# Two side banks of a fused transformer kernel dealt out by kind of job, and transposes of two units joined in the even steps

### What does this kernel compute?

```python
h = _layernorm(x, axis=-1) * (1 + ca) + sa
x = x + ga * _L0_attn_ref(h, wq, wk, wv, wo, ...)   # grouped attention
...
q = _apply_rope(q, cos, sin); k = _apply_rope(k, cos, sin)
scores = einsum('bhqd,bhkd->bhqk', q, k) / sqrt(HD)
probs = softmax(where(causal, scores, min))
o = einsum('bhqk,bhkd->bhqd', probs, v) ... @ wo.T
...
x = x + gb * _L0_ffn_ref(h, ...)     # attention, 16 heads of 32
x = x + ga * _L1_attn_ref(h, ...)    # attention, 16 heads of 32, upper mask
x = x + gb * _L1_ffn_ref(h, ...)     # MLP with looked-up weights
```

### What was edited?

Bank 6 now takes q, the output products and two of the norm's transposes, bank 7 takes kv, the other two and all six transposes of queries and keys. The output products start at steps 18, 22, 26 and 30 and fill two steps each, in every iteration; the separate, earlier list for the last one is gone, and each gate comes two steps after the start of its product. The six transposes run in even steps from 18 on, queries ahead of keys. `LAG` goes from 4 to 5, and TensorE makes the transposes of units t - 5 and t - 4 both in the even step t, behind the scores; odd steps have none. The products with the values stay in their steps, and the eviction of a value group comes one step earlier.

```diff
@@ -145,8 +145,8 @@
             self.taken.append(self.taken[-1] + self.by_act(u))
         self.values_step = {}
         for g, (h, G, _, _) in enumerate(self.group):
-            for m in range(TT + 1):
-                self.values_step[self.step(self.end(g)) + self.LAG + 2 + m] = (g, m)
+            for m in range(TT):
+                self.values_step[self.step(self.end(g)) + self.LAG + 1 + m] = (g, m)
         self.nmax = c.sb("nmax", [P, self.SMALL])
         self.sums = c.sb("sums", [P, self.SMALL])
         self.rs = c.sb("rs", [P, self.SMALL])
@@ -211,13 +211,12 @@
     def values_at(self, t):
 
 
+        return self.values_step.get(t, (None, None))
+
+    def group_at(self, t):
+
         g, m = self.values_step.get(t, (None, None))
-        return (g, m) if g is not None and m < TT else (None, None)
-
-    def group_at(self, t):
-
-        g, m = self.values_step.get(t, (None, None))
-        return g if m == TT else None
+        return g if m == TT - 1 else None
 
 
     def pe_scores(self, pe, u, q, k):
@@ -766,7 +765,7 @@
     sel = c.sb("sel", [P, B])
 
     fl = Flow(c, bank, [(ITS, HC, HD, True, (1, 2, 3), 2), (B, MH, MD, True, (1, 3, 4), 3), (B, MH, MD, False, (1, 3, 4), 3)],
-              GAP, 4, pt, wt, consts)
+              GAP, 5, pt, wt, consts)
     res = Gated(c)
     lk = Lookup(c, *lookup, 0, idb, eq, lut_w)
     norm = NormFlow(c, None, ident, res.x, None, None, *next_norm, hh=hh, rows=B + NB)
@@ -810,28 +809,27 @@
     NPC = len(pieces)
 
 
-    SIDE = {6: (("q", 0), ("q", 1), ("q", 2), ("n", 0), ("q", 3), ("n", 2), ("o", 0), ("t", 1), ("t", 2), ("o", 2), ("t", 5)),
-            7: (("kv", 0), ("kv", 1), ("kv", 2), ("n", 1), ("kv", 3), ("n", 3), ("t", 0), ("o", 1), ("t", 3), ("t", 4), ("o", 3))}
-    O_AT, LAST_O_AT = (17, 21, 25, 29), (18, 20, 22, 24)
-    T_AT, N_AT = (19, 21, 23, 25, 27, 29), (11, 13, 15, 17)
-
-    def gqa_jobs(o_at):
+    SIDE = {6: (("q", 0), ("q", 1), ("q", 2), ("n", 0), ("q", 3), ("n", 2), ("o", 0), ("o", 1), ("o", 2), ("o", 3)),
+            7: (("kv", 0), ("kv", 1), ("kv", 2), ("n", 1), ("kv", 3), ("n", 3)) + tuple(("t", n) for n in range(NT))}
+    NQT = HC // 2
+    O_AT, T_AT, N_AT = (18, 22, 26, 30), (18, 20, 22, 24, 26, 28), (11, 13, 15, 17)
+
+    def gqa_jobs():
         at_step = {s: [] for s in range(STEPS)}
         for t in range(TT):
             for z in range(2):
                 at_step[4 * t + z] += [("q", t, 2 * z), ("q", t, 2 * z + 1)]
                 at_step[4 * t + 2 + z] += [("kv", t, 2 * z), ("kv", t, 2 * z + 1)]
-        for n, s in enumerate(o_at):
-            at_step[s] += [("o", n, 0)]
-            at_step[s + 1] += [("o", n, 1), ("o", n, 2)]
-            at_step[s + 2] += [("o", n, 3)]
+        for n, s in enumerate(O_AT):
+            for z in range(2):
+                at_step[s + z] += [("o", n, 2 * z), ("o", n, 2 * z + 1)]
         for n, s in enumerate(T_AT):
             at_step[s] += [("t", n, 0)]
         for n, s in enumerate(N_AT):
             at_step[s] += [("n", n, 0)]
         return at_step
 
-    AT, LAST_AT = gqa_jobs(O_AT), gqa_jobs(LAST_O_AT)
+    AT = gqa_jobs()
     ROPE_Q_AT, ROPE_KV_AT = (2, 6, 10, 14), (4, 8, 12, 16)
     ADD_Q_AT, ADD_K_AT = (3, 7, 11, 15), (5, 9, 13, 17)
     G_VAR_AT, G_POW_AT, G_RSTD_AT, G_XN_AT = 3, 3, 5, 6
@@ -845,7 +843,7 @@
     gates = {}
     for r in range(ITS - 1):
         for t in range(TT):
-            gates[STEPS * (r + 1) + ((20, 24, 28, 32) if r < ITS - 2 else (21, 23, 25, 27))[t]] = (r, t)
+            gates[STEPS * (r + 1) + O_AT[t] + 2] = (r, t)
 
     def target(it, kind):
 
@@ -1219,10 +1217,10 @@
                     return
                 act.wait_ge(s_tr, NT * i + n + 1)
                 src = bank[6 if ("t", n) in SIDE[6] else 7]
-                if n < GC:
-                    act.activation(kt[:, i % 2, n, :], src[:, :], ACT.Copy).then_inc(s_qt, 1)
+                if n >= NQT:
+                    act.activation(kt[:, i % 2, n - NQT, :], src[:, :], ACT.Copy).then_inc(s_qt, 1)
                 else:
-                    act.activation(qt[:, i % 2, n - GC, :], src[:, :], ACT.Copy, scale=HD ** -0.5).then_inc(s_qt, 1)
+                    act.activation(qt[:, i % 2, n, :], src[:, :], ACT.Copy, scale=HD ** -0.5).then_inc(s_qt, 1)
 
             def take(it, j):
                 kind, n = JOBS[j]
@@ -1484,7 +1482,7 @@
                 it, s = heads_at(step)
                 if step in gates:
                     r, t = gates[step]
-                    res.dve_gate(dve, r, t, bank[6 + t % 2])
+                    res.dve_gate(dve, r, t, bank[6])
                 if it is not None:
                     n, z = divmod(s - GATE_AT, PARTS)
                     if 0 <= n < TT and z == 0:
@@ -1697,12 +1695,12 @@
                         mm.then_inc(res.s_y, 1)
                 elif kind == "t":
                     if n == 0:
+                        pe.wait_ge(s_qadd, TT * (i + 1))
+                    if n == NQT:
                         pe.wait_ge(s_kadd, 2 * TT * (i + 1))
-                    if n == GC:
-                        pe.wait_ge(s_qadd, TT * (i + 1))
                     for t in range(TT):
-                        src = kn[:, t, n, :, :].rearrange("p d e -> p (d e)") if n < GC else \
-                            qn[:, t, (n - GC) * P:(n - GC + 1) * P]
+                        src = kn[:, t, n - NQT, :, :].rearrange("p d e -> p (d e)") if n >= NQT else \
+                            qn[:, t, n * P:(n + 1) * P]
                         mm = pe.transpose(bank[b][:, t * P:(t + 1) * P], src, ident[:, :])
                     mm.then_inc(s_tr, 1)
                 else:
@@ -1883,15 +1881,16 @@
                                  lambda hh: m_vsum[:, hh % MH * MD:(hh % MH + 1) * MD])
 
             def turn(step):
-                u = fl.unit_at(step - fl.LAG)
-                if u is not None:
-                    fl.pe_turn(pe, u)
+                for back in (fl.LAG, fl.LAG - 1):
+                    u = fl.unit_at(step - back)
+                    if u is not None:
+                        fl.pe_turn(pe, u)
 
             def side(step):
                 gi, gs = gqa_at(step)
                 it, s = heads_at(step)
                 if gi is not None:
-                    for kind, n, k in (LAST_AT if gi == ITS - 1 else AT)[gs]:
+                    for kind, n, k in AT[gs]:
                         gqa_side(gi, kind, n, k)
                     if gi == -1 and 0 <= gs - FIRST_T_AT < KT:
                         if gs == FIRST_T_AT:
@@ -1930,7 +1929,6 @@
                     side(step)
                 else:
                     side(step)
-                    turn(step)
                     values(step)
                     values(step + 1)
             for c in range(F_FILL, MLP + F_LAG):
```

### What did one profiled run look like?

The page is one execution under the profiler, slowest core; times in us unless marked ns, Lnnn a source line. Parts: engine busy times, 40 slices in busy tenths (PEclk is TensorE's granted clock), DMA queues, the critical chain, the costliest instruction groups (busy, mean ns, idle before and its releaser), DMA issues. The chain is left out here.

```text
span 2552.2 us, 43160 instructions
## 1 busy us (share of the span) xinstructions
PE 2378.0 (93%) x13984; PEld 1610.8 (63%) x13984; DVE 1763.5 (69%) x4221; ACT 1216.3 (48%) x3463; POOL 851.0 (33%) x1251
## 2 busy tenths in 40 slices
PE   5889999999999999987999999999999999999996
PEld 3556566666666666654666666666666665788885
DVE  5787878887787778787577877878687877312222
ACT  2354544444444444445366666676656656211111
POOL 2343434444444343332144444444343434000000
PEclk8999999999999999997999999999999998999998
DMA  9233221222232222113232122322212142701101
GB/s 347 92 117 101 100 84 63 88 75 100 84 108 73 78 84 84 63 55 125 92 112 81 59 92 82 114 80 80 89 41 100 57 172 92 276 34 71 37 17 37
DMA packets 101614, 238.34 MB, mean 93 GB/s; under 512 B 19689, under 2 KB 23785, under 8 KB 96785
## 3 DMA queue, kind: packets, MB, share of 16 engines
q1 hardware_dynamic: 101392, 235.60, 26.0%
HBM read 155.28 MB, written 80.30 MB: 92 GB/s over the span
## 5 line engine op out<-in xcount | busy, mean ns | idle before, releaser
L348 POOL TENSOR_SCALAR lay_w<-lay_w,lay_rs 128x128 f32<-128x128 f32 (+3 forms) x1024 | 696.3, 689 | 1254.8 <-DVE lay_rs L301 1254.0
L335 ACT ACTIVATE lay_w<-bank,lay_nmax 128x128 f32<-128x128 f32 (+3 forms) x1024 | 541.2, 529 | 824.4 <-DVE lay_nmax L288 817.0
L288 DVE TENSOR_REDUCE lay_nmax<-bank 128x1 f32<-128x128 f32 (+3 forms) x1024 | 493.1, 483 | 388.7 <-PE bank L238 385.6
L250 PE MATMUL bank<-all_ident,lay_w 128*128 128x128 f32 x2560 | 458.0, 278 | 13.8 <-ACT lay_pt L318 6.0
L649 DVE SCALAR_TENSOR_TENSOR lay_lut_w<-lay_eq,lay_lut,lay_lut_w 128x528 f32<-128x528 bf16 x480 | 419.2, 873 | 1.7
L318 ACT ACTIVATE lay_pt<-bank 128x128 f32<-128x128 f32 (+3 forms) x768 | 318.8, 415 | 76.6 <-PE bank L250 74.9
L250 PEld LDWEIGHTS bank<-all_ident,lay_w 128*128 128x128 f32 x2560 | 305.8, 143 | 56.3 <-issue 14.4
L1657 PE MATMUL bank<-lay_f_h,lay_f_w 128*128 128x512 f32 (+1 forms) x1056 | 255.2, 394 | 0.0
L1657 PE MATMUL bank<-lay_wo,lay_ot 128*128 128x512 f32 x768 | 211.7, 412 | 39.6 <-ACT lay_qt L1225 24.4
L234 PE MATMUL bank<-lay_m_kt,lay_m_qt 32*128 32x256 f32 (+3 forms) x1024 | 237.9, 485 | 6.1 <-ACT lay_w L335 5.6
L234 PE MATMUL bank<-lay_kt,lay_qt 64*128 64x128 f32 (+3 forms) x1024 | 224.2, 491 | 13.3 <-ACT lay_w L335 12.0
(11 more groups left out here) (157 smaller groups left out, 2987.7 us busy)
## 6 DMA issues: line engine op xcount, KB each, us to landing
h_work<-lay_hh SPq DMA_DIRECT2D x60, 512.0 KB, 3.0
lay_h<-h_work SPq DMA_DIRECT2D x15, 2048.0 KB, 8.1
x_work<-lay_x SPq DMA_DIRECT2D x24, 1024.0 KB, 4.7
lay_x<-x_work SPq DMA_DIRECT2D x24, 1024.0 KB, 6.1
w_work<-lay_lut_w SPq DMA_DIRECT2D x32, 528.0 KB, 3.1
lay_f_w<-w_work SPq DMA_DIRECT2D x11, 1536.0 KB, 11.8
lay_m_h<-h_work SPq DMA_DIRECT2D x8, 2048.0 KB, 8.0
lay_lut_w<-in_idx_dram SPq DMA_DIRECT2D x32, 264.0 KB, 2.9
```

The lines of the kernel that those rows point to most:

```text
L250: mm = pe.transpose(self.bank[self.TURNED[u % len(self.TURNED)]][:, to * P:(to + 1) * P], self.w[:, u % self.WR, m * P:(m + 1) * P], self. ...
L288: dve.tensor_reduce(self.nmax[:, u % self.SMALL:u % self.SMALL + 1], self.scores(u)[:, 0:n * P], AX, ALU.max, negate=True).then_inc(self.s ...
L335: act.activation(self.w[:, u % self.WR, 0:n * P], self.scores(u)[:, 0:n * P], ACT.Exp, bias=self.nmax[:, k:k + 1], accum_out=self.sums[:, ...
L348: pool.tensor_scalar(w, w, self.rs[:, k:k + 1], 1.0, ALU.mult, ALU.mult).then_inc(self.s_norm, 1)
```

### How fast was the old version?

| what | value |
|---|---|
| time, median of 3 runs (lowest to highest) | 2554.51 us (2551.62 to 2560.52) |
| the profiled execution's own time | 2554.26 us |
| its span | 2552.2 us |
| TensorE busy (share of the span) | 2378.0 us (93%) |
| VectorE, ScalarE, GpSimd busy | 1763.5, 1216.3, 851.0 us |
| granted TensorE clock, mean | 0.976 |
| TensorE busy from 364 to 1064 us, grouped stage | 658 of 700 us |
| TensorE busy from 1364 to 2164 us, 16-head stage | 778 of 800 us |

### What happened to the run time?

Slower: a run takes 2.4% more time than it did.

The change makes the kernel slower: 2615.61 us median against 2556.57 us of the kernel before on the same chip, a ratio of 1.0235 (95% interval 1.0208 to 1.0261), some 59 us more. The profiled execution has a span of 2612.5 us against 2552.2.

What follows compares the result with a forecast made beforehand. TensorE, busy for 93% of the span, was taken to bound both attention stages. The terms summed as 2554.5 - 55 - 5 + 7 = 2501.5 us, put at 2503 us for a busier VectorE, range 2480 to 2538.

Steps and rivals of the forecast that it cites:

- The joined transposes: Both attention stages: joining two units' transposes saves a matmul-kind switch and value groups leave one step earlier; together 5 us gained.
- The handovers of the side banks: Grouped stage: TensorE idles 69.3 us at handovers of its two side banks; parting their jobs returns about 55 us.
- The strongest way to the other side: Evictions and slot releases one step closer to next use: 171 waits of 0.6 us, 102 us, about 2605 us; slower 0.08.
- The boundary: End of grouped stage: later last output products delay the load of the next stage's input; TensorE waits 7 us more.

### Why was the prediction wrong?

The forecast was 2503 us, faster; the measured time is 2615.6 us. The main cause: with the transposes of two units joined, the evictions of the turned weights stand one step later in the queues of ScalarE and VectorE, while the products with the values and the transposes of the even units stay where they were. TensorE then waits 88 us for ScalarE's evictions ahead of transposes and 48 us ahead of the values, where it waited 6 us and nothing before. Differences below between kernels of different chips are good to some 4 us.

- **The joined transposes: the step that failed.** They were entered at no cost, even as part of a 5 us gain, on the ground that TensorE's work stays the same. The work did stay (busy time 2388.5 us against 2378.0), the distances didn't. Joined transposes on the old banks made the kernel 1.7% slower (1.0145 to 1.0195). On the new banks they turn 2528.7 us into 2615.6, 87 us: 38 in the grouped stage, 7 at the boundary to the next, 32 in the 16-head stage and 11 behind it. No run shows the 5 us gain. What was counted into it as a gain, value groups evicted one step earlier, shows up as a wait instead: VectorE waits 61.6 us and 15.4 us for ScalarE's half of a group, where before it waited 0.5.
- **The handovers of the side banks: right in kind, too large in size.** About 55 of 69.3 us of waiting were expected back. With the banks and the job list alone the kernel ran 1.15% faster (ratio 0.9885, interval 0.9865 to 0.9904), about 30 us. TensorE's idle time in the grouped stage fell by 48 us, near the forecast, but the stage became only 32 us shorter: scores of a pair's second head waited for exponents, and the scores' busy time grew from 195.1 to 225.7 us. Of the 69.3 us, 4.7 lay ahead of the first transposes of all and stayed. Two step counts behind this term were too generous: the bank of the transposed queries and keys is emptied one step before its next use and not two, and the last add of the queries stands three steps ahead of their transposes, not four. Little came of either, a wait of 0.7 us.
- **The strongest way to the other side was the right one.** It named evictions and slots one step closer to their next use, with 171 waits of 0.6 us, 102 us and a time near 2605 us. Measured: 121 waits for ScalarE's evictions of 0.73 us on average, 88 us, and 48 us for the values, which the sentence didn't have; exponents waited 58.7 us for their slots, against 2.1 before. What was wrong is its chance of 0.08. The rows of before that should have raised it are those of VectorE: a step is about 2 us of TensorE, and a burst of two lookup terms and a gate's product takes 2.6 us of VectorE's queue (0.29, 1.64 and 0.68 us), more than the one step of slack that was left.
- **The boundary: right in its wait, not in its worth.** 7 us of waiting for the next stage's input were charged to the later output products; the projection behind the grouped stage waits 7.28 us for its load. But on the banks alone, where it waits 8.5 us, the earlier output products took that wait away and gained only 4.0 us, because other waits of that stretch took the rest. The stretch stayed at 132 us, against 125 in the kernel before, so why it is longer is open, and that the charge is close to the difference is luck.

What shows the cause rather than argues it: moving the values and the group evictions two steps later in the change took 26 us off (2589.5 us), and moving the even unit's evictions to the step of its transposes as well took 50 us off in all (2565.5 us). That second move alone gained nothing (2628.8 us, ratio 1.0278 against 1.0235 for the change), since the values' wait grew to 100.4 us; the slacks have to be given back together. And one step more before every eviction, with banks parted and transposes and group evictions left in place, gave 2721.3 us against 2528.7. How the 26 us divide between the values and VectorE's wait for ScalarE's half of a group, which both went away by one edit, was not separated.

What stays open are the other 37 of the 87 us: 7 in the grouped stage, 5 at the boundary, 18 in the 16-head stage and 8 behind it. Two waits are longer there than with the banks alone: scores for exponents (66.9 us against 21.0) and TensorE's side jobs for the later group evictions (26.7 us against 15.4), which moving the values brought in. The waits don't add up to time: in the grouped stage scores wait 26 us more for exponents and the stage is 7 us longer. Waits of exponents for their slots are short there (22.0 us against 14.1), which speaks for a small part of the slots; in the place shown in the last section the exponent waited for its maximum, which stood behind the gate's product in VectorE's queue. No run separates these, and a sixth slot was not tried.

### What carries over to other kernels?

In a software pipeline with fixed steps, moving one engine's work by a step moves the work of those that drain it; count, for every consumer, how many steps lie between the drain's place in its own queue and the consumer, and compare that with the longest burst that can stand ahead of it there. Idle time at one handover can hide the cost of another, so of two halves of a change the good one and the bad one are best timed apart: here they gave -1.15% (banks parted) and +1.7% (transposes joined) alone, and +2.35% together. Where a wait moves on when it is removed, remove the next one with it before giving the theory up: here one alone gave 2628.8 us, both 2565.5.

### What did the runs show of the hardware?

Scores of two heads, 64 rows of the array each, run side by side: four instructions for 512 columns take 1.13 us together, and 1.80 us where the second head's had to wait for an exponent, with no idle time shown (both in the kernel with the banks alone, where the exponent ended at 614.02 us, inside the scores' 613.48 to 615.28). Such a wait hides in busy time. The Trainium skill, TensorEngine Tiling (Array Packing), section The Solution, says that the array can work as independent smaller tiles. These rows agree as far as they go.

Where the second head's wait is long it shows apart. The change with the values two steps later and the even unit evicted in the step of its transposes has, in one place of the grouped stage:

```profile
617.19 1.12 PE L233 MATMUL bank<-lay_kt,lay_qt 64*128 64x512 f32 x2
617.19 0.68 DVE L380 TENSOR_TENSOR lay_tmp<-bank,lay_gate 128x512 f32<-128x512 f32 x1
617.79 0.54 DVE L287 TENSOR_REDUCE lay_nmax<-bank 128x1 f32<-128x384 f32 x1
...
618.37 0.58 ACT L334 ACTIVATE lay_w<-bank,lay_nmax 128x384 f32<-128x384 f32 x1 [1.98 <-DVE lay_nmax L287]
...
619.09 1.12 PE L233 MATMUL bank<-lay_kt,lay_qt 64*128 64x512 f32 x2 [0.77 <-ACT lay_w L334]
```

The first head's scores take 1.12 us, then TensorE idles 0.77 us, then the second head's take 1.12 us more, where a pair side by side takes 1.13 us: a wait that is listed with 0.77 us makes the pair 1.9 us longer here.
